# A scan step by token halves, and the softplus parts of a tile added by TensorE in PSUM

## The chip, the cores and the metric

The kernel runs on one core of one Trainium2 chip. The metric is the device time of one launch in microseconds (us). All tensors are float32.

## The reference, cut to what matters

Two layers work on 4 images of 256 channels and 64 x 64 pixels. The change touches the first, a selective scan over the 8 groups of 32 channels ("tokens") of every pixel, forward and backward. Its core, for each pixel and direction:

```python
xz = xf @ W_in                                # xf: pixels x 8 tokens x 32
xp, z = xz[..., :64], xz[..., 64:]
x_dbl = xs @ W_x                              # 2 step sizes, 16 B, 16 C
delta = softplus(dts @ W_dt + b_dt + b_dt)
h = exp(delta * A) * h + (delta * u) * B      # a step of the scan, for 64 x 16 states
y = sum over the 16 states of h * C
```

Then follow a skip term, a product with gelu(z), `W_out`, a group normalisation and a residual. The second layer (convolutions with a sampled neighbourhood, 4 x 16 blocks) is not touched.

## The kernel before, in words

**Tiles and groups.** An image of the first layer is done in 16 tiles of 256 pixels (`TILES`). The 8 tokens lie in 4 quads (q) of 32 partitions; both directions lie side by side in the 512 columns of a row, `WIDE`, so a step of the scan for 128 partitions is one operation of 128x512. The 64 x 16 states of a pixel are taken in 8 groups of 128 (`GROUPS`, index `gi`). The tiles are walked by `walk`: two at the start, a hardware loop over pairs of tiles, two at the end. Every engine runs its own `tile_steps` with this order of groups written out by hand, and they meet by semaphores.

**The scan on VectorE (DVE).** For a group, `tile_steps` of the vector block does the forward and the backward scan over the four quads as a chain of products f[n] and sums s[n], y0 and y1 (L1349 to L1402): f[1], `last_step` (L1331) of the group before, s[1], f[2], s[2], f[3], s[3], f[4] (with the two halves of the row swapped, `pair`), y0, the sum s[3] (L1378), f[5], y1, s[2], f[6], y0, s[1]. Each of them increments the semaphore `chain`; `k.after(m)` makes the next wait until step m of the group has finished, and m is the step just issued. `USED[q]` and `BOTH[q]` are the counts at which dec[q] has been read and S[q] is final.

**ScalarE (ACT)** computes exp(delta * A) for the next group into PSUM: `exps`, q = 3, 2 and 1 for group gi+1 after `USED[q]` of group gi, then q = 0 for group gi. **GpSimd (POOL)** multiplies du with B for group gi+1 (`products`, L490), then the states with C (`weigh_c`, L481) for q = 3, 2, 1 after `BOTH[q]`, and q = 0 in the next group. **TensorE (PE)** spreads delta (L615) and gathers y (L631 to L634). **SyncE (SP)** stores delta and du of the next tile to DRAM and reads them back spread over partitions.

**The next tile's operands** are made meanwhile, one after another through a single PSUM bank, `p_misc`. In `misc_use(T, gi, slot)` each group has slots 1 to 4. PE waits until ACT (or DVE) has emptied the bank (`misc`, semaphore `misc_free`), fills it and counts `misc_full`; a tile has `PER` such uses. In order of (group, slot): `inner` (0,2) (0,4), `step_sizes` (1,2), `outputs` of the tile before (1,4), `step_sizes_out` (2,1) (2,3), `b_and_c` (3,1), a copy of C (3,4), `gates` (4,1) (4,2), `c_and_b` (4,4), `sum_states` (5,2), then copies of B and C.

On ACT slot 1 comes ahead of the exponential for q = 3, slot 2 between it and those for q = 2 and 1, and slots 3 and 4 behind the four. Gelu, Ln and Exp each need their table loaded when the one before was another.

**The softplus** of the next tile is spread over the engines. ACT writes the linear part to `delta` and |x| to `sp_e` (`soft_in`, L949 and L950), then in `softplus` the steps Exp, Relu, Relu, Square, Identity (L958 to L966), and Ln (L969) at (3,4). DVE adds up the parts in group 4 in three steps of 128x1024, `delta_step` 0, 1 and 2, each behind one step of the scan:

```python
sp_u  = min(sp_e, SMALL) * sp_u               # L1291, behind f[2], waits soft_act
delta = max(delta, 0) + du                    # L1294, behind s[2]
delta = (delta - logc[2]) + sp_u              # L1297, behind f[3]
```

At the end of group 4 POOL waits for them and multiplies du = delta * u (L506). In group 5, DVE multiplies C by B from `p_misc` (`multiply`, L1315) behind s[1], with the operand of `c_and_b`, and later, behind f[6], multiplies the sum over states from `p_misc` by du (`times_du`, L1319).

## Time and profile before

| | us |
|---|---|
| median of 3 runs (8911.07 to 8914.8) | 8914.72 |
| the profiled execution's own time | 8918.4 |
| its span, first to last instruction | 8916.6 |
| DVE busy in the span | 7210.6 (81%) |
| PE busy | 6600.5 (74%) |
| POOL busy | 5733.2 (64%) |
| ACT busy | 3477.0 (39%) |

The profile is of one execution. Busy time counts from the start to the end of each instruction of an engine; consecutive instructions of DVE overlap a little, so an instruction's duration is longer than the distance to the next start. In a timeline the columns are start, duration, engine, line, operation, tiles written and read, shapes and count, and in brackets the idle time of the engine just before and what ended it. A 128x512 float32 matmul shows as two records. PEclk is the granted TensorE clock as a share of 2.4 GHz: 1.00 is 2.4 GHz, 0.50 is 1.2 GHz.

### The profile page before, as it was taken

How to read it: one execution, taken by the hardware profiler on the slowest of the kernel's cores; microseconds unless marked ns; L12 is line 12 of the kernel's file. 1: busy time of each engine (PE TensorE's matmuls, PEld its weight loads, DVE VectorE, ACT ScalarE, POOL GpSimd, SP SyncE). 2: the span in 40 equal slices, each digit the busy share in tenths (PEclk: the TensorE clock that was granted, in tenths of full speed). 3: DMA queues.
4: the chain of work that ended last, by engine and by line, in shares of the span. 5: the costliest groups of instructions: out<-in, count | busy, mean ns of one | idle time of the engine just before them, and what ended most of it. 6: DMA issues, size and time to landing. Idle time of an engine off the chain costs nothing. (4 is left out here: it accounts for less than half of the span.)

```text
span 8916.6 us, 81939 instructions
## 1 busy us (share of the span) xinstructions
PE 6600.5 (74%) x15536; PEld 2382.9 (27%) x15536; DVE 7210.6 (81%) x11265; ACT 3477.0 (39%) x4939; POOL 5733.2 (64%) x4570
## 2 busy tenths in 40 slices
PE   6666666789666666679967666767996666666799
PEld 1111111255211111125511111113551111111355
DVE  6999999854699999985479999998637999999853
ACT  4444444222444444422344444442234444444222
POOL 6888888320688888832068888882207888888220
PEclk6666666899666666689966666568996666666899
DMA  5566566200566556610056565661005655566100
GB/s 139 162 166 161 159 163 164 70 9 17 136 166 162 159 159 167 165 59 9 17 140 170 160 162 162 165 164 52 9 19 149 166 158 156 160 164 163 53 9 19
DMA packets 363861, 1072.23 MB, mean 120 GB/s; under 512 B 43056, under 2 KB 61880, under 8 KB 361400
## 3 DMA queue, kind: packets, MB, share of 16 engines
q1 hardware_dynamic: 363448, 1068.36, 44.0%
q14 instruction: 354, 2.90, 0.1%
q8 instruction: 59, 0.97, 0.0%
HBM read 992.69 MB, written 75.50 MB: 120 GB/s over the span
## 5 line engine op out<-in xcount | busy, mean ns | idle before, releaser
L481 POOL TENSOR_TENSOR arena<-arena 128x512 f32<-128x512 f32 x2048 | 2582.5, 1268 | 868.2 <-DVE arena L1402 354.0
L490 POOL TENSOR_TENSOR arena<-arena 128x512 f32<-128x512 f32 x2048 | 2715.0, 1355 | 350.6 <-DMA arena<-scr 242.8
L995 ACT ACTIVATE p_six<-arena,a_neg 128x512 f32<-128x512 f32 x1536 | 1033.4, 685 | 2391.5 <-DVE p_six L1374 1450.7
L615 PE MATMUL p_six<-arena,w_spread 32*128 32x512 f32 x1024 | 866.2, 938 | 528.5 <-DVE arena L1331 528.4
L634 PE MATMUL p_y<-arena,gather 128*32 128x512 f32 x4096 | 813.3, 879 | 37.9 <-POOL arena L481 37.1
L526 POOL TENSOR_TENSOR arena<-img 128x320 f32 (+1 forms) x256 | 192.9, 790 | 821.1 <-DVE st L1517 475.6
L609 PE MATMUL p_misc<-arena,copy_b 32*128 32x512 f32 x512 | 528.8, 1133 | 253.9 <-ACT arena L977 248.6
L526 POOL TENSOR_TENSOR arena<-arena 128x320 f32 (+1 forms) x128 | 93.3, 760 | 851.3 <-PE p_six L824 687.2
L1349 DVE TENSOR_TENSOR p_six<-p_six,arena 128x512 f32<-128x512 f32 x512 | 355.9, 695 | 311.5 <-ACT p_six L995 163.2
L977 ACT ACTIVATE arena<-p_misc 128x512 f32<-128x512 f32 x512 | 302.7, 591 | 638.8 <-PE p_misc L609 638.8
L609 PE MATMUL p_misc<-arena,copy_c 32*128 32x512 f32 x512 | 422.7, 917 | 131.6 <-DVE arena L1319 79.4
L594 PE MATMUL p_misc<-arena,w_bc 128*128 128x512 f32 x256 | 228.7, 1047 | 385.6 <-ACT arena L950 385.6
L615 PEld LDWEIGHTS p_six<-arena,w_spread 32*128 32x128 f32 x1024 | 217.7, 258 | 1082.4 <-DVE arena L1331 795.3
L600 PE MATMUL p_misc<-arena,w_cb 128*128 128x512 f32 x256 | 235.8, 1074 | 288.2 <-ACT arena L940 273.0
L1524 DVE TENSOR_TENSOR arena<-arena,p_six 128x256 f32<-128x256 f32 x192 | 72.3, 417 | 447.7 <-PE p_six L824 222.1
L578 PE MATMUL p_misc<-xt,w_in_z 128*128 128x512 f32 x256 | 261.9, 1126 | 217.2 <-ACT arena L977 213.1
L1374 DVE TENSOR_TENSOR p_six<-p_six,arena 128x512 f32<-128x512 f32 x512 | 357.9, 699 | 17.4
L1358 DVE TENSOR_TENSOR p_six<-p_six,arena 128x512 f32<-128x512 f32 x512 | 357.5, 698 | 15.6
L1377 DVE TENSOR_TENSOR arena<-p_six,arena 128x512 f32<-128x512 f32 x512 | 353.7, 691 | 17.6
L1368 DVE TENSOR_TENSOR p_six<-p_six,arena 128x512 f32<-128x512 f32 x512 | 356.0, 695 | 13.3
L1401 DVE TENSOR_TENSOR arena<-p_six,arena 128x512 f32<-128x512 f32 x512 | 353.1, 690 | 15.4
L1362 DVE TENSOR_TENSOR arena<-p_six,arena 128x512 f32<-128x512 f32 x512 | 353.0, 689 | 15.5
(176 smaller groups left out, 13421.9 us busy)
## 6 DMA issues: line engine op xcount, KB each, us to landing
arena<-scr SPq DMA_DIRECT2D x1536, 512.0 KB, 4.8
arena<-scr SPq DMA_DIRECT2D x512, 256.0 KB, 5.0
scr<-arena SPq DMA_DIRECT2D x448, 128.0 KB, 3.6
xt<-in_x_pair SPq DMA_DIRECT2D x64, 256.0 KB, 4.8
arena<-in_x SPq DMA_DIRECT2D x4, 4096.0 KB, 12.6
out<-arena SPq DMA_DIRECT2D x32, 512.0 KB, 2.7
wx<-in_block SPq DMA_DIRECT2D x8, 1920.0 KB, 8.3
c_dsc<-in_dsc SPq DMA_DIRECT2D x1, 768.0 KB
```

What stands on the lines that cost most here:

```text
L481: nc.gpsimd.tensor_tensor(S[:, gi % 2, q, :], S[:, gi % 2, q, :], crep[:, buf, q, :], ALU.mult).then_inc(w_ready, 1)
L490: nc.gpsimd.tensor_tensor(g[:, gi % 2, q, :], du_s[:, q, :], brep[:, q, :], ALU.mult).then_inc(g_done, 1)
L609: mm(p_misc[:], wt[QS[q], :], bc[QS[q], :], start=True, stop=True).then_inc(misc_full, 1)
L615: mm(dec[:, q, :], w_spread[QS[q], gi % GPH, :], delta[QS[q], buf, gi // GPH, :], start=True, stop=True).then_inc(delta_mm, 1)
L634: i = mm(p_y[QS[q], :], gather[:, gi % GPH, :], S[:, gi % 2, q, :], start=False, stop=gi % GPH == GPH - 1)
L995: fn(dec[:, q, :], src, ACT.Exp, scale=a_neg[:, gi:gi + 1]).then_inc(exp_done if q else exp0_done, 1)
L1349: m = k.step(tt(f[1], a[1], x[0], ALU.mult))
L1358: m = k.step(tt(f[2], a[2], s[1], ALU.mult))
L1368: m = k.step(tt(f[3], a[3], s[2], ALU.mult))
L1374: m = k.step(tt(pair(f[4]), pair(a[3]), pair(s[3])[:, ::-1, :], ALU.mult))
L1377: m = k.step(tt(y0, f[4], x[3], ALU.add))
L1401: m = k.step(tt(y0, f[6], x[1], ALU.add))
```

## The change

It has two parts.

1. **Steps of the scan by token half.** s[1], f[2], s[2], f[3], s[3], f[4] and y0 of each group become two operations of 128x256 each (`TOKENS`), 22 counted steps in place of 15. Each waits for `k.n - 1`, all but the step issued last, in place of the step issued last. The last six steps of a group stay as they are.

2. **The delta of the next tile.** `soft_in` writes Relu in place of the linear value, so the maximum is taken there. ACT adds a constant (`logc[7]`, the negative of `logc[2]`) to the Ln part by an Identity of 128x1024 behind Ln; `delta_step` 0 waits for seven steps of ACT in place of six. `delta_step` 1 and 2 are left out of the tiles (they stay ahead of an image). In their place PE adds the three parts with three matmuls with the unit matrix into `p_misc` for each of two halves (`delta_sum`, slots (4,3) and (4,4)), and ACT copies each sum back to `delta`. `c_and_b` moves from (4,4) to (5,1). POOL's product du waits for both copies. A tile has 21 uses of `p_misc` in place of 19. `outputs` behind the last tile counts by three, to make up for the two uses that are missing there.

```diff
@@ -255,16 +255,18 @@
-        LEAD, PER = 18, 19
-        DSTEPS, SOFT = 3, 6
+        LEAD, PER = 18, 21
+        DSTEPS, SOFT = 3, 7
         NORM_AT = [0, CC + 9, 2 * CC + 18]
         NORM_VEC = NORM_AT[2] + 4 + 9
         NORMS = 3
-        CPER = 15
-
-
-        USED = {3: 7, 2: 10, 1: 13}
-        BOTH = {3: 9, 2: 12, 1: 15}
+        CPER = 22
+
+
+        USED = {3: 13, 2: 17, 1: 20}
+        BOTH = {3: 16, 2: 19, 1: 22}
+
+        TOKENS = (slice(0, TILE), slice(TILE, WIDE))
         EXP_ORDER = (3, 2, 1, 0)
@@ -497,12 +499,12 @@
                     if gi < 7 or not T.last:
-                        products(T, (gi + 1) % GROUPS, gi + 1, LEAD + 14 if gi == 7 else None)
+                        products(T, (gi + 1) % GROUPS, gi + 1, LEAD + 16 if gi == 7 else None)
                     for q in (3, 2, 1):
                         weigh_c(T, T.buf, gi, gi, q)
                     if gi == 4 and not T.last:
                         nb = 1 - T.buf
-                        pool.wait_ge(soft_vec, T.at(DSTEPS, 2 * DSTEPS))
+                        pool.wait_ge(misc_free, T.at(PER, LEAD + 12))
                         nc.gpsimd.tensor_tensor(du[:, nb, :, :], delta[:, nb, :, :], u[:, nb, :, :],
@@ -588,6 +590,15 @@
+            def delta_sum(T, buf, h):
+
+                pe.wait_ge(soft_vec, T.at(DSTEPS, 2 * DSTEPS))
+                misc(T)
+                parts = delta[:, buf, h, :], du[:, buf, h, :], sp_u[:, h, :]
+                for n, part in enumerate(parts):
+                    i = mm(p_misc[:], eye[:], part, start=n == 0, stop=n == 2)
+                i.then_inc(misc_full, 1)
+
             def b_and_c(T, buf):
@@ -656,7 +667,9 @@
                     gates(T, nb, slot - 1)
-                if (gi, slot) == (4, 4):
+                if (gi, slot) in ((4, 3), (4, 4)):
+                    delta_sum(T, nb, slot - 3)
+                if (gi, slot) == (5, 1):
                     c_and_b(T, nb)
@@ -946,7 +960,7 @@
                 full(T)
-                fn(delta[:, buf, h, :], p_misc[:], ACT.Identity, bias=bdt2[:, h:h + 1])
+                fn(delta[:, buf, h, :], p_misc[:], ACT.Relu, bias=bdt2[:, h:h + 1])
                 fn(sp_e[:, h, :], p_misc[:], ACT.Abs, bias=bdt2[:, h:h + 1]).then_inc(misc_free, 1)
@@ -968,6 +982,13 @@
+                    after(6)
+                    fn(du[:, buf, :, :], du[:, buf, :, :], ACT.Identity, bias=logc[:, 7:8]).then_inc(soft_act, 1)
+
+            def delta_sum(T, buf, h):
+                full(T)
+                fn(delta[:, buf, h, :], p_misc[:], ACT.Identity).then_inc(misc_free, 1)
+
             def b_and_c(T):
@@ -1020,7 +1041,9 @@
                     gates(T, nb, slot - 1)
-                if (gi, slot) in ((4, 4), (5, 2)):
+                if (gi, slot) in ((4, 3), (4, 4)):
+                    delta_sum(T, nb, slot - 3)
+                if (gi, slot) in ((5, 1), (5, 2)):
                     T.misc += 1
@@ -1289,13 +1313,12 @@
                     stt(out=sp_u[:], in0=sp_e[:], scalar=SMALL, in1=sp_u[:],
-                        op0=ALU.min, op1=ALU.mult).then_inc(soft_vec, 1)
+                        op0=ALU.min, op1=ALU.mult).then_inc(soft_vec, DSTEPS if more else 1)
                 if n == 1:
                     stt(out=delta[:, buf, :, :], in0=delta[:, buf, :, :], scalar=0.0, in1=du[:, buf, :, :],
                         op0=ALU.max, op1=ALU.add).then_inc(soft_vec, 1)
                 if n == 2:
-                    stt(out=delta[:, buf, :, :], in0=delta[:, buf, :, :], scalar=logc[:, 2:3], in1=sp_u[:],
-                        op0=ALU.subtract, op1=ALU.add).then_inc(soft_vec, 1)
+                    tt(delta[:, buf, :, :], delta[:, buf, :, :], sp_u[:], ALU.add).then_inc(soft_vec, 1)
                 if n == 3:
@@ -1311,18 +1334,15 @@
                 def multiply():
-                    dve.wait_ge(misc_full, T.at(PER, 2 * PER + (7 if first else LEAD + 10)))
+                    dve.wait_ge(misc_full, T.at(PER, 2 * PER + (7 if first else LEAD + 12)))
                     tt(prod, bc[:], p_misc[:], ALU.mult).then_inc(misc_free, 1)
                 def times_du(buf):
-                    dve.wait_ge(misc_full, T.at(PER, 2 * PER + (8 if first else LEAD + 11)))
+                    dve.wait_ge(misc_full, T.at(PER, 2 * PER + (8 if first else LEAD + 13)))
                     tt(z[:], p_misc[:].unsqueeze(1).broadcast_to((P, HALVES, WIDE)), du[:, buf, :, :],
                        ALU.mult).then_inc(misc_free, 1)
                 return multiply, times_du
-
-            def pair(a):
-                return a.rearrange("p (a b) -> p a b", a=2)
@@ -1351,30 +1371,28 @@
                     k.after(m)
-                    m = k.step(tt(s[1], f[1], x[1], ALU.add))
+                    for h in TOKENS:
+                        k.step(tt(s[1][:, h], f[1][:, h], x[1][:, h], ALU.add))
                     if shared:
                         multiply()
-                    k.after(m)
-                    m = k.step(tt(f[2], a[2], s[1], ALU.mult))
-                    if soft:
-                        delta_step(T, nb, 1, 0)
-                    k.after(m)
-                    m = k.step(tt(s[2], f[2], x[2], ALU.add))
-                    if soft:
-                        delta_step(T, nb, 1, 1)
-                    if gi == 2 and not T.first:
-                        tile_stats(T, t)
-                    k.after(m)
-                    m = k.step(tt(f[3], a[3], s[2], ALU.mult))
-                    if soft:
-                        delta_step(T, nb, 1, 2)
-                    k.after(m)
-                    m = k.step(tt(s[3], f[3], x[3], ALU.add))
-                    k.after(m)
-                    m = k.step(tt(pair(f[4]), pair(a[3]), pair(s[3])[:, ::-1, :], ALU.mult))
+                    for n in (2, 3):
+                        for h in TOKENS:
+                            k.after(k.n - 1)
+                            k.step(tt(f[n][:, h], a[n][:, h], s[n - 1][:, h], ALU.mult))
+                        if soft and n == 2:
+                            delta_step(T, nb, 1, 0)
+                        for h in TOKENS:
+                            k.after(k.n - 1)
+                            k.step(tt(s[n][:, h], f[n][:, h], x[n][:, h], ALU.add))
+                        if gi == 2 and n == 2 and not T.first:
+                            tile_stats(T, t)
+                    for h, mirror in (TOKENS[::-1], TOKENS):
+                        k.after(k.n - 1)
+                        m = k.step(tt(f[4][:, h], a[3][:, h], s[3][:, mirror], ALU.mult))
                     assert m == USED[3]
-                    k.after(m)
-                    m = k.step(tt(y0, f[4], x[3], ALU.add))
+                    for h in TOKENS[::-1]:
+                        k.after(k.n - 1)
+                        m = k.step(tt(y0[:, h], f[4][:, h], x[3][:, h], ALU.add))
                     assert k.step(tt(s[3], s[3], f[4], ALU.add)) == BOTH[3]
```

**The scan on DVE, from s[1] on, in a group without softplus.** Before, each row reads what the row ahead of it wrote, and the wait on `chain` is for it:

```order
L1354 TENSOR_TENSOR arena<-p_six,arena 128x512 [waits chain]
L1278 REGISTER_ALU
L1358 TENSOR_TENSOR p_six<-p_six,arena 128x512 [waits chain]
L1278 REGISTER_ALU
L1362 TENSOR_TENSOR arena<-p_six,arena 128x512 [waits chain]
```

Now, with new line numbers (L1375 is s[1], L1381 f[n], L1386 s[n]):

```order
L1375 TENSOR_TENSOR arena<-p_six,arena 128x256 [waits chain]
L1375 TENSOR_TENSOR arena<-p_six,arena 128x256
L1302 REGISTER_ALU
L1381 TENSOR_TENSOR p_six<-p_six,arena 128x256 [waits chain]
L1302 REGISTER_ALU
L1381 TENSOR_TENSOR p_six<-p_six,arena 128x256 [waits chain]
L1302 REGISTER_ALU
L1386 TENSOR_TENSOR arena<-p_six,arena 128x256 [waits chain]
L1302 REGISTER_ALU
L1386 TENSOR_TENSOR arena<-p_six,arena 128x256 [waits chain]
```

Every step stands there twice with half the columns, and the wait of a row is for the row two ahead of it.

**PE behind the second gate, groups 4 and 5.** Before (L578 is the gate, L600 C and B for DVE's product, L615 the spread of delta, L631 the skip term that begins the gather):

```order
L578 MATMUL p_misc<-xt,w_in_z 128x512 [waits misc_free]
L569 REGISTER_ALU
L600 MATMUL p_misc<-arena,w_cb 128x512 [waits misc_free]
L600 MATMUL p_misc<-arena,w_cb 128x512
L614 REGISTER_ALU [waits delta_ok]
L615 MATMUL p_six<-arena,w_spread 128x512 [waits outer]
L628 REGISTER_ALU
L631 MATMUL p_y<-arena,skip 128x512 [waits w_ready]
```

Now (L580, L611, L626 and L642 are the same four, L599 the sums):

```order
L580 MATMUL p_misc<-xt,w_in_z 128x512 [waits misc_free]
L595 ISA
L571 REGISTER_ALU [waits soft_vec]
L599 MATMUL p_misc<-arena,eye 128x512 [waits misc_free]
L599 MATMUL p_misc<-arena,eye 128x512 x2
L571 REGISTER_ALU [waits soft_vec]
L599 MATMUL p_misc<-arena,eye 128x512 [waits misc_free]
L599 MATMUL p_misc<-arena,eye 128x512 x2
L571 REGISTER_ALU
L611 MATMUL p_misc<-arena,w_cb 128x512 [waits misc_free]
L611 MATMUL p_misc<-arena,w_cb 128x512
L625 REGISTER_ALU [waits delta_ok]
```

Between the gate and C and B stand two more uses of `p_misc`, each with a wait until ACT has emptied it.

**ACT in group 4, now** (L1016 is the exponential, L954 the Gelu, L990 the copy of a sum):

```order
L954 ACTIVATE arena<-p_misc 128x512 [waits misc_full]
L1014 REGISTER_ALU [waits delta_in]
L1016 ACT_TABLE_LOAD
L1016 ACTIVATE p_six<-arena,a_neg 128x512 [waits chain]
L1014 REGISTER_ALU [waits delta1_in]
L1016 ACTIVATE p_six<-arena,a_neg 128x512 [waits chain]
L1009 REGISTER_ALU
L1016 ACTIVATE p_six<-p_six,a_neg 128x512 [waits delta_mm]
L945 REGISTER_ALU
L990 ACTIVATE arena<-p_misc 128x512 [waits misc_full]
L945 REGISTER_ALU
L990 ACTIVATE arena<-p_misc 128x512 [waits misc_full]
```

The two copies stand behind all exponentials of the group and ahead of the first one of the next.

## Rows read from the trace of the kernel before

**Rows 1.** The page: busy us, share of the span and instructions.

```profile
PE 6600.5 (74%) x15536; PEld 2382.9 (27%) x15536; DVE 7210.6 (81%) x11265; ACT 3477.0 (39%) x4939; POOL 5733.2 (64%) x4570
```

**Rows 2.** The answer on line L1291 in 226 to 1302 us, and its waits.

```profile
L1291 DVE SCALAR_TENSOR_TENSOR arena<-arena x12: 1478/1480/1485, 226.4 to 1301.7; 128x1024 f32<-128x1024 f32 x12
...
  ACT arena L969: 10.1, 12
```

**Rows 3.** Timeline of DVE, the first steps of a plain group.

```profile
1044.01 0.69 DVE L1349 TENSOR_TENSOR p_six<-p_six,arena 128x512 f32<-128x512 f32 x1
...
1045.21 0.68 DVE L1354 TENSOR_TENSOR arena<-p_six,arena 128x512 f32<-128x512 f32 x1
1045.92 0.70 DVE L1358 TENSOR_TENSOR p_six<-p_six,arena 128x512 f32<-128x512 f32 x1
...
1050.18 0.68 DVE L1378 TENSOR_TENSOR arena<-arena,p_six 128x512 f32<-128x512 f32 x1
```

**Rows 4.** Timeline of DVE in the second layer: two sums, two steps that read them.

```profile
1911.37 0.75 DVE L1524 TENSOR_TENSOR arena<-arena,p_six 128x256 f32<-128x256 f32 x2 [6.89 <-PE p_six L781]
1912.04 0.74 DVE L1528 SCALAR_TENSOR_TENSOR arena<-arena,p_six 128x256 f32<-128x256 f32 x2
```

**Rows 5.** Timeline of ACT, an exponential of group 2 and Ln of group 3.

```profile
991.51 0.69 ACT L995 ACTIVATE p_six<-arena,a_neg 128x512 f32<-128x512 f32 x1 [1.24 <-DVE p_six L1393]
...
1006.03 1.15 ACT L969 ACTIVATE arena<-arena,logc 128x1024 f32<-128x1024 f32 x1
```

**Rows 6.** Timeline from the first softplus step in group 4 to group 6.

```profile
1007.21 1.48 DVE L1291 SCALAR_TENSOR_TENSOR arena<-arena 128x1024 f32<-128x1024 f32 x1 [0.84 <-ACT arena L969]
...
1008.61 0.68 DVE L1362 TENSOR_TENSOR arena<-p_six,arena 128x512 f32<-128x512 f32 x1
...
1014.48 0.69 ACT L995 ACTIVATE p_six<-arena,a_neg 128x512 f32<-128x512 f32 x1 [4.09 <-DVE p_six L1374]
...
1016.48 0.60 ACT L940 ACTIVATE arena<-p_misc 128x512 f32<-128x512 f32 x1
...
1017.13 3.78 PE L600 MATMUL p_misc<-arena,w_cb 128*128 128x512 f32 x4 [4.68 <-ACT arena L940]
...
1021.39 2.35 POOL L506 TENSOR_TENSOR arena<-arena 128x1024 f32<-128x1024 f32 x1
1021.80 0.67 DVE L1315 TENSOR_TENSOR arena<-arena,p_misc 128x512 f32<-128x512 f32 x1
...
1031.05 1.23 DVE L1319 TENSOR_TENSOR arena<-p_misc,arena 128x1024 f32<-128x1024 f32 x1 [1.19 <-PE p_misc L605]
...
1033.38 0.69 DVE L1349 TENSOR_TENSOR p_six<-p_six,arena 128x512 f32<-128x512 f32 x1
```

**Rows 7.** Groups of instructions, 226.4 to 1301.7 us: count, busy us, mean ns, idle before.

```profile
L600 PE MATMUL p_misc<-arena,w_cb 128*128 128x512 f32 x44 | 41.5, 1097 | 49.1 <-ACT arena L940 49.1
...
L1294 DVE SCALAR_TENSOR_TENSOR arena<-arena 128x1024 f32<-128x1024 f32 x11 | 18.6, 1691 | 0.0
...
L481 POOL TENSOR_TENSOR arena<-arena 128x512 f32<-128x512 f32 x352 | 444.1, 1268 | 143.3 <-DVE arena L1402 61.3 <-DVE arena L1331 36.3 <-DVE arena L1391 25.3
...
L969 ACT ACTIVATE arena<-arena,logc 128x1024 f32<-128x1024 f32 x11 | 12.6, 1148 | 0.1
```

**Rows 8.** Windows (busy us by engine, PEclk, DMA share, GB/s), and timeline of PE.

```profile
1017.10:1020.80 3.70, 3.67 (x4) 1.17 (x4) 3.67 (x7) 3.16 (x4) 1.92 (x3) 0.50 0.26 66
...
1079.90:1081.90 2.00, 1.99 (x8) 1.44 (x8) 0.74 (x2) 1.70 (x3) 1.17 (x1) 1.00 0.15 29
...
1079.90 1.13 PE L623 MATMUL p_misc<-arena,w_out 128*128 128x256 f32 x4 [0.68 <-ACT arena L945]
...
1093.61 3.78 PE L594 MATMUL p_misc<-arena,w_bc 128*128 128x512 f32 x4 [6.87 <-ACT arena L950]
1097.32 1.14 PE L615 MATMUL p_six<-arena,w_spread 32*128 32x512 f32 x2
```

**Rows 9.** Timeline of DVE, the first step of group 2 of a tile.

```profile
1081.15 0.70 DVE L1349 TENSOR_TENSOR p_six<-p_six,arena 128x512 f32<-128x512 f32 x1 [1.44 <-ACT p_six L995]
```

More of the change, by code:

```diff
@@ L86, in two_layer_program @@
         RISE, MID, REST = math.sqrt(0.3275552771), -0.7631784827, 0.8092182177
-        logc = sb("logc", [P, 7])
+        logc = sb("logc", [P, 8])
         arena = sb("arena", [P, ARENA])
@@ L616, in spread_delta, with outputs @@
                    start=True, stop=True).then_inc(delta_mm, 1)
-            def outputs(T):
+            def outputs(T, uses=1):
                 pe.wait_ge(yg_ok, T.at(HALVES, 0))
@@ L624, in outputs @@
                                start=h == 0, stop=h == 1)
-                i.then_inc(misc_full, 1)
+                i.then_inc(misc_full, uses)
             def gather_y(T, buf, gi, more):
@@ L912, in one_image @@
                 gather_y(T, 1, GROUPS - 1, -1)
-                T.misc = -1
-                outputs(T)
+                T.misc = -3
+                outputs(T, 3)
                 norm_matmuls(image, 0, CC, same64)
@@ L977, in repeat, with outputs @@
                 fn(dst[:, q, :], p_misc[:], ACT.Identity).then_inc(misc_free, 1)
-            def outputs(T, t):
+            def outputs(T, t, uses=1):
                 full(T)
@@ L982, in outputs @@
                 fn(img[:, :, rows, 1:W + 1], p_misc[:].rearrange("p (c r w) -> p c r w", c=CC, w=W),
-                   ACT.Identity).then_inc(misc_free, 1)
+                   ACT.Identity).then_inc(misc_free, uses)
             def exps(T, gi, more, q, lead=False):
@@ L1237, in _ @@
             fn(logc[:, 2:3], logc[:, 3:4], ACT.Ln, bias=logc[:, 1:2]).then_inc(a_exp, 1)
+            act.wait_ge(a_exp, 4)
             def one_image(image, nxt):
@@ L1242, in one_image @@
                 T = Tile(image * TILES, TILES, 0)
-                T.misc = -1
-                outputs(T, TILES)
+                T.misc = -3
+                outputs(T, TILES, 3)
                 norm_root(image, 0, CC)
@@ L1657, in _ @@
             dve.wait_ge(a_exp, 3)
+            nc.vector.tensor_scalar(logc[:, 7:8], logc[:, 2:3], -1.0, None, ALU.mult).then_inc(a_exp, 1)
             def one_image(image, nxt):
```

## The prediction

> **What bounds the kernel now.** I read the page first: VectorE (DVE) is busy for 81% of the span, TensorE (PE) 74%, GpSimd (POOL) 64%, ScalarE (ACT) 39% [rows 1]. DVE is the engine to follow, but only where it does not wait. The answer on the line of the first softplus step (L1291, `delta_step` 0) gives the length of a tile: it starts at 226.4 us and for the twelfth time at 1301.7 us, so 97.75 us a tile, and DVE waits for ACT's Ln ahead of it in all twelve, 10.1 us in all, 0.84 us each [rows 2]. The timeline of one plain group of eight comes next [rows 3]: two DVE steps that need nothing of each other start 0.60 us apart (L1349 to L1354 is two of them, 1.20), a step that waits for the one before it 0.71 to 0.73 us later (L1354 to L1358). So a wait between neighbours costs about 0.125 us, and a group has six such waits between L1354 and L1378, that stretch lasting 4.97 us. The last thing to see is the stretch from the softplus to the group after the shared product [rows 6]: what PE does between the second gate's Gelu (1016.48) and DVE's product with C and B (L1315, 1021.80).
>
> **The steps by token.** Seven of a group's steps become fourteen halves of 256 columns, each waiting for the one before its neighbour. The second layer already has this pattern: two 128x256 sums take 0.75 us together where one takes 0.417, so the second starts 0.333 after the first, and the two steps that wait for them start 0.67 us after the first sum, with no wait seen [rows 4]. Fourteen halves are 14 x 0.333 = 4.67 us in place of 4.97: **0.30 us less a group**, where DVE sets the pace. The Trainium skill (VectorE: DVE Perf Modes, section The DRAIN you can't avoid) says that the next operation does not start until the pipe has emptied, and advises few operations. By that rule the halves would start 0.417 apart, 5.84 us a group. The 0.75 us of the pair above speaks against it; what it would make of the time is the third rival below.
>
> Where is that 0.30 kept? Not in group 3 and the head of group 4: there ACT sets the pace, with the softplus, copies out of `p_misc` and a table load between the exponential at 991.51 and the end of Ln at 1007.18 [rows 5], and DVE only arrives earlier to wait. Not in group 1: POOL's product for group 0, PE's gathers, the step sizes and ACT's copies end in a wait of 1.44 us ahead of group 2 [rows 9], and that ring does not shorten. Groups 7 and 0 keep 0.30 each, group 2 0.17 (the tile's statistics already stood in one of its six gaps), group 6 about half, as ACT's exponential for group 7 is close behind a DMA there. Together **-0.9 us a tile**, groups 4 and 5 apart.
>
> **ScalarE's constant.** Relu for Identity costs nothing, it is the same instruction with another function. The added Identity over 128x1024 follows Ln, must wait for it, and DVE's first softplus step waits for both. Its nearest row is Ln itself, 1.148 us [rows 7], so the step starts **1.16 us later** (0.01 for the handover). DVE waits there already, so nothing hides it: it comes on top in full.
>
> **The sums on TensorE.** Call the start of L1291 zero. Before, the product L1315 starts at 14.59 and group 6 at 26.17 [rows 6]. After, two DVE operations of 128x1024 are gone (L1294 1.69 us, L1297 its like [rows 7]). DVE goes on at 1.40 (L1291 to L1362), does ten halves, 3.33, and from 4.73 the full steps: sum, f[5], the gate, y1, sum at 0.60 each, so f[6] starts at 7.73 and ends at 8.42. Two more, the next group's three and its two halves bring L1315 to 11.5, if its operand is there.
>
> It is not, and this is the heart of the forecast. All of it goes through one PSUM bank, `p_misc`, one use after another. ACT may take the exponential for q=3 after the second half of f[4], 4.15, so 4.18 to 4.87; 1.31 us for the table load ahead of the Gelu (from 1014.48 + 0.69 to 1016.48 [rows 6]) and 0.60 for the Gelu make the bank free at 6.78. Only then PE starts the first sum, 0.05 us later. Before, 3.78 us of C-and-B matmuls followed here and ended just ahead of L1315. Now there stand first three 128x512 matmuls, an eviction, three more, an eviction, and then the same C-and-B. A 128x512 matmul with 128-column weights takes 1.87 us at a granted clock of 0.50, which is 1.2 GHz (3.71 to 3.78 for two), and 1.0 at 1.00, which is 2.4 GHz (L623 and its like, four matmuls of 256 columns, 1.99 us) [rows 6, 8]. In group 3 two such matmuls start from idle at 1093.61, take 3.78 us, and the next one, L615 at 1097.32, is fast, 1.14 us [rows 8]. So I take two low and one high for the first sum, and high for what follows with pauses of 0.7 us: 2 x 1.87 + 1.0 = 4.75, end 11.6; eviction 0.60 and two handovers, 12.25; 3 x 1.0, 15.2; eviction, 15.9; C and B, 2.0, 17.9. L1315 starts at 18.0: **DVE waits 6.5 us where it waited for nothing.**
>
> Behind it: 0.60, twelve halves 4.0, then five steps, and the product L1319 at 25.7. POOL's `du` product (2.35 us [rows 6]) can start only at 16.0 instead of right behind its last product of group 4; queued behind it on POOL are the product of group 4 that the gather needs and the four of group 6, 1.25 us each by their distance, 1.27 by the record [rows 7]. They end at 19.6 and 24.6; PE then needs about 4 us at the high clock to the state sum, 23.6, so L1319 is not late, and loses the wait that it had, 1.19 us here [rows 6]. SP's stores for the next tile stand behind the group's last product as before. Group 6 starts at 28.1 against 26.2: **+1.9 us**.
>
> **The sum.** 1.9 + 1.16 - 0.9 = 2.2 us a tile; 15 tiles of each of 4 images prepare a next one: +132 us. The last tile of an image has no softplus and keeps about 2.4: -10 us. The profiled execution took 8918.4 us, so 9040; the median of the runs stands 3.7 lower, so **9036 us, 1.4% slower**. The one unknown size is the clock in the handshake; its ends are 1.0 and 1.87 us a matmul. The lead of an image (one tile's softplus on DVE, one waited step less) is under 1 us.
>
> **The rivals.**
> 1. *The clock is high from the first sum.* It then ends at 9.8, but ACT is busy until 10.0 with three exponentials; evictions and sums bring L1315 to 16.3, 1.7 us sooner. With group 6 keeping its 0.30, a tile costs +0.3 us: 60 x 0.3 - 10 = +8, 8923 us, **no change**. This is the case on the other side, and it decides the sign once the wait at L1315 falls under about 4.6 us. For it: PE has work up to shortly before. Against: the C-and-B pair in the same place runs at 0.50 in the trace, and the mean record of its matmuls is 1.10 us in eleven tiles, near the low end [rows 7, 8].
> 2. *The clock stays low throughout.* First sum +0.9, second +2.7, C and B +1.85: +5.4 us a tile, 60 x 7.6 - 10, about 9360 us. For it: the same 1.10 us, so that the pair there is seldom fast. Against: the fast one behind two slow ones at 1097.32 [rows 8]. Halfway, one us or two a tile more, lies at 9100 to 9160.
> 3. *The halves are fed more slowly than the pair of the second layer.* At 0.417 a half, 1.18 us a group: four groups in full and some 1.6 us around the handshake, +6.3 us a tile, near 9410 us.
> 4. *A gain that I do not see*, say from POOL running quicker beside fewer DVE steps of 128x1024. POOL is busy 64% [rows 1] and has slack, so nothing comes of it unless it sets the pace somewhere; a saving of half to one and a half us a tile more than in case 1 gives 8830 to 8890 us.
>
> **How the numbers follow.** Forecast (8965 to 9110) 0.63; clock high 0.12; clock low or halfway above 9110 0.15; slow halves 0.04; unseen gain 0.06. About 0.2% is what a measurement can tell from no change, 18 us. Faster 0.07, same 0.09, slower 0.84. The range reaches from the clock-high case, 8925, to the halfway one, 9160; what lies beyond holds the full low clock, the slow halves and the unseen gain.
>
> **What would show it.** In the profile after: DVE idle ahead of the C-and-B product, 5 to 8 us each time, ended by the matmul that fills it, 60 times, and this the largest wait of DVE; idle ahead of the first softplus step over 2 us, ended by the new Identity; half steps 0.333 apart, and DVE's busy time down; the tile 99 to 101 us. Wrong is the heart of it if that wait is under 4 us or if the tile is shorter than 97.7 us; wrong in a size if the six eye matmuls take far from 7.7 us a tile.

## The result, and the profile after

| | before | after |
|---|---|---|
| median of 4 runs in one comparison, us | 8914.76 (8911.07 to 8920.16) | 9035.68 (9031.61 to 9038.47) |

The span of the profiled execution after is 9036.0 us. The ratio is 1.0135, with a 95% interval of 1.0117 to 1.0152: the changed kernel is 1.35% slower, 121 us. The forecast was 9036 us.

The first line of the page answers to [rows 1]. DVE has 3465 instructions more and is busy for 231 us less, and yet the span is longer: what DVE saved, it now waits.

```profile
PE 6906.1 (76%) x16256; PEld 2505.3 (28%) x16256; DVE 6979.6 (77%) x14730; ACT 3626.6 (40%) x5123; POOL 5613.4 (62%) x4570
...
L599 PE MATMUL p_misc<-arena,eye 128*128 128x512 f32 x720 | 458.4, 787 | 208.5 <-ACT arena L954 167.0
```

L599 is the new sums. The trace records a 128x512 matmul as two instructions, so 720 records are six matmuls in each of 60 tiles, and 458.4 / 60 = 7.64 us a tile.

The line of the first softplus step, now L1315, answers to [rows 2]; the window holds its twelve starts of the first image:

```profile
L1315 DVE SCALAR_TENSOR_TENSOR arena<-arena x12: 1451/1460/1466, 230.2 to 1329.7; 128x1024 f32<-128x1024 f32 x12
...
  ACT arena L986: 25.1, 12
```

(1329.7 - 230.2) / 11 = 99.95 us a tile, 2.2 more than the 97.75 before. The wait ahead of the step is 2.09 us each in place of 0.84, and the one that ends it is the new Identity (L986). Now the waits of DVE over the whole span (what waits, what ended it, us in total, times, the longest):

```profile
DVE arena L1338 <- PE p_misc L611: 382.7, 63, 7.1
...
DVE p_six L1369 <- ACT p_six L1016: 221.8, 168, 10.8
...
DVE arena L1315 <- ACT arena L986: 183.8, 64, 24.0
```

L1338 is the product with C and B, L1315 of the kernel before. In the tiles it waited for nothing there (2.2 us in all, at three of the four starts of an image). Now it waits in each of the 60 tiles, 6.3 us on average; three starts of an image hold the other 4.5 us. This is the largest wait that DVE has. The same list of the kernel before shows how the others stood:

```profile
DVE p_six L1349 <- ACT p_six L995: 163.2, 152, 10.5
...
DVE arena L1291 <- ACT arena L969: 105.6, 64, 24.3
...
DVE arena L1319 <- PE p_misc L605: 61.0, 63, 2.0
```

The last of them, the product by `du`, now waits 7.7 us in 4 of 64 times. So: C and B +381 us, first softplus step +78, exponentials for group steps +59, product by `du` -53, the loop's turn ahead of a group +5, and -21 in smaller ones (15.5 us of them ahead of L1354 at five turns of the loop, which are gone). The whole list grew from 1548 to 1996 us: +448 us of waits for 119 us of span. DVE's own work had become about 329 us shorter. The parts give nearly that: two operations of 128x1024 a tile, about 3.2 us together by the distance of their starts, 60 x 3.2 = 192, and 512 groups by 0.30 us, 154; together 346.

The stretch from the first softplus step to group 6, which answers to [rows 6] (start, duration, what, and the idle time ahead of it):

```profile
1029.14 1.46 DVE L1315 SCALAR_TENSOR_TENSOR arena<-arena 128x1024 f32<-128x1024 f32 x1 [2.09 <-ACT arena L986]
...
1035.29 0.60 ACT L954 ACTIVATE arena<-p_misc 128x512 f32<-128x512 f32 x1
1035.94 4.47 PE L599 MATMUL p_misc<-arena,eye 128*128 128x512 f32 x6 [3.02 <-ACT arena L954]
...
1040.44 0.60 ACT L990 ACTIVATE arena<-p_misc 128x512 f32<-128x512 f32 x1 [1.36 <-PE p_misc L599]
1041.09 2.84 PE L599 MATMUL p_misc<-arena,eye 128*128 128x512 f32 x6 [0.69 <-ACT arena L990]
1043.97 0.60 ACT L990 ACTIVATE arena<-p_misc 128x512 f32<-128x512 f32 x1 [2.93 <-PE p_misc L599]
1044.62 1.98 PE L611 MATMUL p_misc<-arena,w_cb 128*128 128x512 f32 x4 [0.69 <-ACT arena L990]
1044.65 2.34 POOL L508 TENSOR_TENSOR arena<-arena 128x1024 f32<-128x1024 f32 x1 [4.47 <-ACT arena L990]
...
1046.64 0.69 DVE L1338 TENSOR_TENSOR arena<-arena,p_misc 128x512 f32<-128x512 f32 x1 [5.96 <-PE p_misc L611]
...
1054.35 1.22 DVE L1342 TENSOR_TENSOR arena<-p_misc,arena 128x1024 f32<-128x1024 f32 x1
1056.68 0.69 DVE L1369 TENSOR_TENSOR p_six<-p_six,arena 128x512 f32<-128x512 f32 x1
```

Read it as one chain through the bank `p_misc`: Gelu (L954) reads it empty, three matmuls fill it, ACT empties it (L990), three matmuls, ACT, then C and B, and only then DVE. Each handover costs 0.03 to 0.05 us and each copy 0.60; the matmuls are most of the cost. The windows of PE on the first sum, the second sum, and C and B (busy us by engine, PEclk, DMA share, GB/s):

```profile
1035.90:1040.40 4.50, 4.46 (x6) 1.70 (x6) 4.46 (x9) 3.16 (x4) 2.54 (x2) 0.63 0.34 87
1041.10:1043.90 2.80, 2.80 (x6) 1.05 (x6) 0.00 (x0) 0.00 (x0) 0.00 (x0) 1.00 0.43 111
1044.60:1046.60 2.00, 1.98 (x5) 0.74 (x5) 0.00 (x0) 0.00 (x0) 1.95 (x1) 1.00 0.00 0
```

The granted clock is a mixture of 1.2 and 2.4 GHz in the first sum (0.63) and 2.4 GHz in what follows (1.00). This tile is one of 42 in which the first sum takes 4.3 to 5.2 us; in the other 18 it takes 5.46 to 5.49 us, with 0.50 granted all through. The mean of the 60 is 4.80 us. The second sum takes 2.8 us in every tile.

### The profile page after: what moved, and what is told of

Its sections match the earlier page's. It is cut to its first block and busy times, and to the rows that moved or that the text cites. A ratio compares the mean times of both kernels' runs of the same rounds, so it can differ in the third digit from the quotient of the medians.

```text
span 9036.0 us, 90210 instructions
## 1 busy us (share of the span) xinstructions
PE 6906.1 (76%) x16256; PEld 2505.3 (28%) x16256; DVE 6979.6 (77%) x14730; ACT 3626.6 (40%) x5123; POOL 5613.4 (62%) x4570
## 5 line engine op out<-in xcount | busy, mean ns | idle before, releaser
L483 POOL TENSOR_TENSOR arena<-arena 128x512 f32<-128x512 f32 x2048 | 2575.2, 1270 | 811.8 <-DVE arena L1420 303.3
L492 POOL TENSOR_TENSOR arena<-arena 128x512 f32<-128x512 f32 x2048 | 2600.8, 1301 | 352.6 <-DMA arena<-scr 335.7
L1016 ACT ACTIVATE p_six<-arena,a_neg 128x512 f32<-128x512 f32 x1536 | 1033.1, 685 | 2075.0 <-DVE p_six L1391 1217.0
L626 PE MATMUL p_six<-arena,w_spread 32*128 32x512 f32 x1024 | 890.2, 963 | 436.3 <-DVE arena L1351 436.3
L1381 DVE TENSOR_TENSOR p_six<-p_six,arena 128x256 f32<-128x256 f32 x2048 | 771.7, 423 | 0.0
L1386 DVE TENSOR_TENSOR arena<-p_six,arena 128x256 f32<-128x256 f32 x2048 | 763.6, 414 | 0.0
L1369 DVE TENSOR_TENSOR p_six<-p_six,arena 128x512 f32<-128x512 f32 x512 | 356.1, 696 | 367.9 <-ACT p_six L1016 221.8
L620 PE MATMUL p_misc<-arena,copy_c 32*128 32x512 f32 x512 | 444.0, 960 | 251.2 <-DVE arena L1342 199.0
L599 PE MATMUL p_misc<-arena,eye 128*128 128x512 f32 x720 | 458.4, 787 | 208.5 <-ACT arena L954 167.0
L626 PEld LDWEIGHTS p_six<-arena,w_spread 32*128 32x128 f32 x1024 | 226.9, 269 | 973.7 <-DVE arena L1351 645.9
L580 PE MATMUL p_misc<-xt,w_in_z 128*128 128x512 f32 x256 | 256.3, 1105 | 225.1 <-ACT arena L998 221.0
L1391 DVE TENSOR_TENSOR p_six<-p_six,arena 128x256 f32<-128x256 f32 x1024 | 385.8, 422 | 0.0
L1375 DVE TENSOR_TENSOR arena<-p_six,arena 128x256 f32<-128x256 f32 x1024 | 382.2, 415 | 0.1
L1395 DVE TENSOR_TENSOR arena<-p_six,arena 128x256 f32<-128x256 f32 x1024 | 381.7, 414 | 0.0
L1419 DVE TENSOR_TENSOR arena<-p_six,arena 128x512 f32<-128x512 f32 x512 | 353.5, 690 | 15.4
```

The source lines that it names most:

```text
L483: nc.gpsimd.tensor_tensor(S[:, gi % 2, q, :], S[:, gi % 2, q, :], crep[:, buf, q, :], ALU.mult).then_inc(w_ready, 1)
L492: nc.gpsimd.tensor_tensor(g[:, gi % 2, q, :], du_s[:, q, :], brep[:, q, :], ALU.mult).then_inc(g_done, 1)
L599: i = mm(p_misc[:], eye[:], part, start=n == 0, stop=n == 2)
L620: mm(p_misc[:], wt[QS[q], :], bc[QS[q], :], start=True, stop=True).then_inc(misc_full, 1)
L626: mm(dec[:, q, :], w_spread[QS[q], gi % GPH, :], delta[QS[q], buf, gi // GPH, :], start=True, stop=True).then_inc(delta_mm, 1)
L1016: fn(dec[:, q, :], src, ACT.Exp, scale=a_neg[:, gi:gi + 1]).then_inc(exp_done if q else exp0_done, 1)
```

## The experiments

Each ran beside the kernel before on the same chip, and ratios are against that kernel's time there. Experiments 1 to 4 shared one comparison (kernel before: 8914.68 us), 6 had its own on another chip (8927.0), and 5 and 7 shared a third (8912.87). So a difference in us between kernels of two comparisons is uncertain by some 10 to 20 us. Line numbers are those of each kernel itself.

**1. The halves alone.** The kernel before with its softplus left on DVE, and the change's chain by halves.

```
-                    m = k.step(tt(s[1], f[1], x[1], ALU.add))
+                    for h in TOKENS:
+                        k.step(tt(s[1][:, h], f[1][:, h], x[1][:, h], ALU.add))
...
+                        elif soft:
+                            delta_step(T, nb, 1, 2)
...
+                        if soft and n == 2:
+                            delta_step(T, nb, 1, 1)
```

> The kernel before with the half steps alone; the softplus stays on DVE. My theory (a half costs 0.333 us, six waits of 0.125 us go, and only groups in which DVE sets the pace keep the 0.30 us): about 1.0 us a tile less in groups 0, 2, 6 and 7 and the rest of 4 and 5, 60 tiles, and 2.4 us in each of 4 last tiles: 8915 - 60 - 10 = 8845, DVE idle ahead of the first softplus step up from 0.84 to about 1.3 us. Rival A (all eight groups of all 64 tiles keep 0.30): 8915 - 154 = 8761. Rival B (a half takes its recorded 0.417 us): slower than before, by 0.9 us in some five groups of each tile, above 9150.

Measured: 8854.14 us (8852.11 to 8858.17), ratio 0.9931 [0.9914, 0.9948]: 61 us faster. The halves gain, as forecast, and less by 9 us. Two waits of DVE show what of their 154 us was given back:

```profile
DVE p_six L1351 <- ACT p_six L997: 235.5, 171, 10.8
...
DVE arena L1321 <- PE p_misc L607: 79.9, 61, 3.3
```

The exponentials take back 72 us (163.2 before) and the product by `du` 19 (61.0 before). The second is what the expectation missed: DVE came earlier to a sum that PE does not finish earlier. It also expected the wait ahead of the first softplus step to grow from 0.84 to 1.3 us, and that wait stayed (103.8 us in all, 105.6 before).

**2. The sums and the constant alone.** The changed kernel with the chain of group steps whole again.

```
-                    for h in TOKENS:
-                        k.step(tt(s[1][:, h], f[1][:, h], x[1][:, h], ALU.add))
+                    m = k.step(tt(s[1], f[1], x[1], ALU.add))
```

> The changed kernel with full steps of 512 columns put back; the sums on PE, Relu and the constant stay. My theory: the handshake through the one bank costs as much as in the changed kernel (DVE idle ahead of the product with C and B 6 us a tile), and the 0.9 us a tile of the halves, 0.3 around the handshake and 2.4 in each last tile are lost: 9036 + 72 + 10 = 9118. Rival A (it is the halves that cost and the sums that gain): below 8915. Rival B (the halves only shorten work that waits anyway): 9036 to 9050.

Measured: 9135.65 us (9131.4 to 9139.49), ratio 1.0246 [1.0229, 1.0264]. This half of the change alone costs 221 us, 18 more than expected, and the halves are worth 100 us on top of it, against 61 on the kernel before. The wait for C and B is there without the halves, and in nearly the same size:

```profile
DVE arena L1338 <- PE p_misc L611: 396.9, 63, 7.1
...
DVE arena L1315 <- ACT arena L986: 182.2, 64, 23.3
```

Why the halves are worth more here, the lists of waits tell in the main. The product by `du` waits 9.7 us without them and 7.7 with them, so that it takes nothing back (19 us in experiment 1). The wait for C and B is 14 us shorter with them, since the first sum takes 4.80 us on average and not 5.04. The exponentials take back 63 us and not 72.

**3. The constant in the copy.** The Identity over 128x1024 goes; ACT adds the constant as the bias of the copies that empty the sums.

```
-                    after(6)
-                    fn(du[:, buf, :, :], du[:, buf, :, :], ACT.Identity, bias=logc[:, 7:8]).then_inc(soft_act, 1)
...
-                fn(delta[:, buf, h, :], p_misc[:], ACT.Identity).then_inc(misc_free, 1)
+                fn(delta[:, buf, h, :], p_misc[:], ACT.Identity, bias=logc[:, 7:8]).then_inc(misc_free, 1)
```

> The changed kernel without the Identity of 128x1024 behind Ln: its constant is the bias of the two copies of the sums out of the bank, which are there anyway; the lead of an image keeps the subtraction on DVE. The result is the same. My theory (the Identity stands on the path in full, 1.16 us in each of 60 tiles): 9036 - 70 = 8966, idle ahead of the first softplus step down from 2.09 to 0.93 us. Rival (the path there is another, the wait only moves to the C-and-B product, whose handshake is bound by the exponentials behind it): 9020 to 9036, and the wait at that product up by 1.1 us.

Measured: 8921.79 us (8916.58 to 8928.47), ratio 1.0007 [0.9998, 1.0017]. That is 114 us under the changed kernel, where 70 were expected and the rival said 0 to 16. The wait ahead of the first softplus step fell by 74.5 us (183.8 to 109.3), as it should; the rest is this:

```profile
DVE arena L1336 <- PE p_misc L611: 342.3, 63, 7.3
...
DVE arena L1312 <- ACT arena L983: 109.3, 64, 23.9
```

The C-and-B wait fell by 40 us, though nothing in its chain was taken out. The timeline of PE and its window show why. Here are the gate's matmul (L580), the last that PE does before the first sum, and that sum:

```profile
1013.58 1.70 PE L580 MATMUL p_misc<-xt,w_in_z 128*128 128x512 f32 x2
1016.98 2.84 PE L599 MATMUL p_misc<-arena,eye 128*128 128x512 f32 x6 [1.70 <-ACT arena L954]
```

```profile
1016.98:1019.80 2.82, 2.82 (x6) 1.06 (x6) 2.79 (x6) 2.81 (x4) 1.27 (x1) 1.00 0.55 151
```

PE has been idle for 1.70 us ahead of the first sum and not 3.02, the granted clock is 1.00, and the sum takes 2.84 us in place of 4.47 in this tile. So it is in 29 of the 60 tiles, and in none of the changed kernel. Over all tiles the six matmuls take 402.8 / 60 = 6.71 us and not 7.64.

The length of the pause alone does not decide it. This tile of the same run has a shorter one, and the sum is slow:

```profile
229.03 2.08 PE L580 MATMUL p_misc<-xt,w_in_z 128*128 128x512 f32 x2
232.43 4.86 PE L599 MATMUL p_misc<-arena,eye 128*128 128x512 f32 x6 [1.33 <-ACT arena L954]
...
229.03:231.10 2.07, 2.07 (x6) 0.49 (x2) 2.07 (x7) 1.31 (x2) 1.67 (x3) 0.50 0.73 200
232.43:237.30 4.87, 4.86 (x6) 1.85 (x6) 4.71 (x9) 3.13 (x4) 2.54 (x2) 0.58 0.61 162
```

Here the gate's matmul itself ran at 0.50 throughout (2.08 us). Sorted by that matmul, the tiles of both kernels fall into two kinds. Where it took 1.59 to 1.97 us, so that part of it had the high clock, a pause of 1.42 to 1.81 us was followed by a sum of 2.84 us (29 tiles, all of this run), and one of 2.65 to 4.28 us by a sum of 4.44 to 5.46 us (31 tiles, all of the changed kernel). Where it took 2.08 us, the sum took 4.2 to 5.5 us behind any pause, 31 tiles here and 29 there. So the late first step lengthened PE's pause (1.57 us on average without the Identity, 2.78 with it), and the sum was slow in 29 tiles more: 1.16 us of delay cost about 1.9.

**4. One matmul for each sum.** It leaves out Ln's part and the correction, so that their two matmuls are gone and the rest stands.

```
-                for n, part in enumerate(parts):
-                    i = mm(p_misc[:], eye[:], part, start=n == 0, stop=n == 2)
+                i = mm(p_misc[:], eye[:], delta[:, buf, h, :], start=True, stop=True)
```

> The changed kernel with one matmul for each sum in place of three: delta is only its linear part, the Ln part and the correction are left out. My theory (a chain of uses of one bank, in which the first copy cannot come ahead of the exponentials, which end 10.0 us after the first softplus step, and in which the clock comes up only with matmuls behind one another): four matmuls fewer give less than their 4.47 + 2.84 - 2 x 1.0 us; with the clock low for the C-and-B pair the wait falls from 6.0 to 5.3 us, with it high to 2.9, and I take 4.9: 9036 - 66 = 8970. Rival (the wait is the time of the six matmuls and nothing else): the wait falls by 5 us, to 1, and the time to 8735.

Measured: 8978.97 us (8975.09 to 8987.96), ratio 1.0074 [1.0057, 1.0091], 57 us under the changed kernel (66 were expected). With four of six matmuls gone the wait for C and B still is 5.4 us a tile, where I had taken 4.9:

```profile
DVE arena L1336 <- PE p_misc L609: 329.9, 63, 5.6
```

```profile
L597 PE MATMUL p_misc<-arena,eye 128*128 128x512 f32 x240 | 246.0, 1128 | 269.4 <-ACT arena L952 168.7 <-ACT arena L988 100.7
```

The mean record of the sums rose from 787 to 1128 ns. The windows of one tile, on the first sum, the second, and C and B, have the granted clock at 0.50 all through:

```profile
1027.59:1029.66 2.07, 2.07 (x2) 0.50 (x2) 2.04 (x4) 2.06 (x3) 1.04 (x1) 0.50 0.25 59
1031.30:1033.38 2.08, 2.07 (x2) 0.49 (x2) 1.03 (x3) 0.00 (x0) 0.53 (x1) 0.50 0.99 249
1034.06:1037.84 3.78, 3.78 (x5) 1.24 (x5) 0.00 (x0) 0.00 (x0) 3.76 (x3) 0.50 0.05 12
```

Averaged over the tiles, the two sums became 3.5 us shorter (4.1 in place of 7.6), but C and B took 3.65 us and not 1.98, and the pause between the sums 1.7 us and not 0.69, as ACT's exponentials come first. So most of what the four matmuls gave went to the lower clock and to that pause, and the wait fell by 0.9 us only. What the two extra turns of the bank cost apart from the clock, this run does not separate.

**5. One matmul more for each sum.** The correction is added twice, so that a sum has four parts.

```
-                parts = delta[:, buf, h, :], du[:, buf, h, :], sp_u[:, h, :]
+                parts = delta[:, buf, h, :], du[:, buf, h, :], sp_u[:, h, :], sp_u[:, h, :]
```

> The changed kernel with a fourth matmul in each sum: the correction is added twice, delta is a little too large. My theory (DVE waits for the whole chain of the bank, so every matmul put into it shows): 2 matmuls at the high clock, 0.95 us each, in 60 tiles, 9036 + 114 = 9150. Rival (another engine ends the wait, as ACT by its exponentials or POOL by its products): within 9036 to 9055.

Measured: 9142.84 us (9142.1 to 9146.26), ratio 1.0264 [1.0247, 1.0281], 107 us over the changed kernel (115 by the two ratios), where 114 were expected. The first sum takes 5.99 us on average and not 4.80, the second 3.70 and not 2.84, together 2.05 us more, and the wait for C and B grew by just that, from 6.3 to 8.4 us a tile. Of the 2.05 us a tile, 1.8 came through to the end; the wait for the exponentials fell by 18 us (221.8 to 204.2).

```profile
DVE arena L1338 <- PE p_misc L611: 505.4, 63, 9.3
```

**6. C and B ahead of the sums, and copied out.** On top of experiment 3. C and B take the bank's first turn, ACT copies them to SBUF, and DVE multiplies from there; the sums come behind. The product by `du` and what hangs on it moves to group 6, POOL's product `du` to group 5 behind those for group 6, and SP's stores behind the spread of delta for group 7.

```
-                if (gi, slot) in ((4, 3), (4, 4)):
-                    delta_sum(T, nb, slot - 3)
-                if (gi, slot) == (5, 1):
+                if (gi, slot) == (4, 3):
                     c_and_b(T, nb)
+                if (gi, slot) in ((4, 4), (5, 1)):
+                    delta_sum(T, nb, gi - 4)
...
+                    fn(cb[:], p_misc[:], ACT.Identity).then_inc(misc_free, 1)
...
+                        tt(prod, bc[:], cb[:], ALU.mult).then_inc(prod_ok, 1)
...
+                    if gi == 6 and not T.last:
...
+                        times_du(nb)
```

> On top of bias_in_copy the order of uses is changed: C and B come first behind the gates and ACT copies them to SBUF, DVE multiplies from there; the two sums follow; POOL's product du stands behind its four of group 6, the product of the sum over states by du moves from the end of group 5 to behind s[1] of group 6, and SP's stores stand behind the spread of delta for group 7. The result is the same. My theory (in the changed kernel DVE waits about 6 us a tile only because the product with C and B is queued behind both sums in one bank, while nothing in group 5 needs the sums themselves): that wait goes almost fully, some 1 us comes back ahead of the product by du and some 1 us ahead of group 7, where the next tile's stores are later; about 4 us a tile less than bias_in_copy: 8922 - 240 = 8680. Rival A (the work itself is too much, POOL or the stores set the pace as soon as the wait is gone): 8850 to 8920. Rival B (the wait only moves to the product by du, in full): 8900 or more.

Measured: 8702.63 us (8693.73 to 8712.99), ratio 0.9742 [0.9723, 0.9761]. It beats both kernels, by 2.6% the one before and by 3.7% the changed one, and still adds the parts of delta on TensorE. The expectation was 8680. DVE in the stretch that waited, and POOL beside it (start, duration, what):

```profile
231.80 2.50 POOL L484 TENSOR_TENSOR arena<-arena 128x512 f32<-128x512 f32 x2 [0.66 <-DVE arena L1427]
...
232.83 0.75 DVE L1383 TENSOR_TENSOR arena<-p_six,arena 128x256 f32<-128x256 f32 x2
...
233.50 1.34 DVE L1346 TENSOR_TENSOR arena<-arena,th 128x512 f32<-128x512 f32 x1
...
234.76 0.75 DVE L1393 TENSOR_TENSOR p_six<-p_six,arena 128x256 f32<-128x256 f32 x2
```

L1346 is the product, 60 times with no idle time ahead of it. What DVE waits for in the first layer now is mostly the exponentials:

```profile
DVE p_six L1377 <- ACT p_six L1015: 265.4, 208, 10.8
...
DVE arena L1317 <- ACT arena L985: 107.7, 64, 22.5
```

**7. The same without the halves.** Experiment 6 with the chain of group steps whole, as in experiment 2.

> The kernel with the reordered uses of the bank (cb_copied), with full steps of 512 columns put back. The result is the same. My theory (with the wait at the product with C and B gone, the halves keep 0.30 us in the groups in which DVE sets the pace, now 5 and the rest of 4 as well, about 1.5 us a tile): 8703 + 90 + 10 = 8803. Rival (the halves are worth the same 61 us as on the kernel before): 8764.

Measured: 8762.3 us (8758.46 to 8767.92), ratio 0.9837 [0.9821, 0.9853]. Against experiment 6 the halves are worth 60 us by the medians and 85 by the ratios (0.9837 - 0.9742 = 0.0095), as the two ran in different comparisons; the profiled executions lie 48 us apart. I expected 100 and the rival said 61, and the two runs do not decide between them. DVE's list of waits shows what holds the gain down:

```profile
DVE p_six L1377 <- ACT p_six L1015: 179.4, 161, 10.5
```

With the halves this wait is 265.4 us. So 86 of their 154 us are taken back by the exponentials alone, much as in experiment 1 (72).

## Why the prediction was right

**The handshake.** With the start of the first softplus step as zero, the steps of the forecast stand against the tile above so:

| step | forecast | measured |
|---|---|---|
| first sum starts | 6.83 | 6.80 |
| first sum lasts | 4.75 | 4.47 |
| second sum lasts | 3.0 | 2.84 |
| C and B start | 15.9 | 15.48 |
| product with C and B starts | 18.0 | 17.50 |
| product by `du` starts | 25.7 | 25.21 |
| group 6 starts | 28.1 | 27.54 |

The chain holds, with every start within 0.6 us. Its one open size, the clock, came out where it was put: low at the start of the first sum, high behind it, 7.64 us for the six matmuls against 7.7. "Two low and one high" is a typical tile; in 18 of 60 all three are low. On average over the first image's tiles the stretch grew by 1.8 us, over all 60 by 2.0, forecast 1.9. The wait at the product is 6.35 us there, 6.3 over all, forecast 6.5. That this wait is the cause is shown from three sides: four matmuls less (experiment 4) and two more (5) move it and the time together, and with C and B ahead and copied out (6) it is gone and the kernel is 333 us faster than the changed one, 219 of them beyond experiment 3. Experiment 6 moves other work too, so its gain is that of the new order as a whole.

**The constant.** The wait ahead of the first softplus step rose by 1.25 us a tile, forecast 1.16 in full. But its price was more than the term: taken out, it gave 114 us and not 70, since its delay also lengthened PE's pause ahead of the sums. The forecast held this effect in the handshake's clock without knowing that it came from there. As a term on top of the rest, the constant was mis-sized by 44 us.

**The halves.** Fourteen go in 4.64 us from 1014.58 to 1019.22, forecast 4.67:

```profile
1014.58 0.75 DVE L1375 TENSOR_TENSOR arena<-p_six,arena 128x256 f32<-128x256 f32 x2
...
1019.22 0.68 DVE L1396 TENSOR_TENSOR arena<-arena,p_six 128x512 f32<-128x512 f32 x1
```

So the third rival is out. The prediction took from the Trainium skill (VectorE: DVE Perf Modes, section The DRAIN you can't avoid) that the next operation waits for the empty pipe. The same section adds that a next operation which is not held starts earlier. The trace agrees with the addition: half steps with records of 0.42 us start 0.333 apart, and splitting seven steps into fourteen made each run of them shorter. So the third rival rested on half of what the section says. The 0.9 us a tile that the forecast kept outside the handshake came to about 0.8 in the first image: elsewhere a tile grew by 2.2 - 1.8 = 0.4, and that is the 1.25 of the constant less the halves. Over all four images a tile grew by 2.04 us and the stretch by 1.97, so there the halves gave about 1.2 outside it.

**The rivals.** A high clock from the first sum (8923) did not come, nor a low one throughout (9360). Experiment 3 shows how near the first stood: without the constant the clock is high from the first sum in 29 of 60 tiles, and the time is 8921.8. In such a tile the product starts 16.20 us after the first softplus step (1010.22 to 1026.42), where the rival's working had 16.3. That the time meets the rival's 8923 is chance, as that working kept the constant and had the high clock in every tile. No gain from POOL is seen in the time, though POOL was busy for 120 us less. The closeness of 9035.68 to 9036 is partly luck. A tile grew by 2.04 us and not 2.2, 7 to 10 us less in 60 tiles. All the rest, the last tiles above all, gave about -3 us, where the forecast had -10. These two misses cancel.

## What to carry to other kernels

Where one PSUM bank serves several uses in turn, write its uses down in queue order and ask which one the pacing engine waits for; put that one first and copy it out. Moving work from the busiest engine to an idle one pays only if the hand-back is not on the first one's path: about 330 us of work came off DVE here, and 448 us of waits went on. Halving dependent steps hides the wait between neighbours, but price it by what the next wait takes back, 60 to 100 us kept of 154 here.

## What the runs showed of the hardware

- A delay on one engine had a second price through the clock of another: behind a matmul of 1.7 us, part of it at the high clock, 3.02 us of idle PE went with a granted clock of 0.63 in the next three matmuls and 4.47 us, 1.70 us of it with 1.00 and 2.84 us. Behind a matmul that ran at 0.50 throughout, 1.33 us of idle went with 0.58 and 4.86 us.
- Fewer matmuls did not make a stretch shorter in proportion: one per sum in place of three took their mean record from 787 to 1128 ns, and that of C and B behind them went to a granted clock of 0.50 as well.
- The product with C and B from SBUF (L1346 of experiment 6) takes 1.34 us, where the one from PSUM took 0.69 with the same shape. Sums of 128x512 in the second layer with both operands in the arena take 0.68 to 0.72. No run tried why this one is slower, but the trace has a strong hint. In all 60 tiles a product of POOL is running when it starts, and it ends 0.54 to 0.55 us after that product of POOL (in the tile above 234.84 and 234.30). In experiment 7 it takes 1.38 to 1.42 us and ends by the same 0.54 to 0.55 us behind POOL. So it looks held by POOL. At 0.66 us in 60 tiles that may hold another 40 us, by estimate.
